# Router logits from raw rows, bias rows on TensorE, the next float as one product, and new queue orders

## The chip, the cores and the metric

The kernel runs on the 8 cores of one Trainium2 chip, each core on its own 256 of 2048 rows, with no exchange between cores. The time is the device time of the slowest core, in microseconds. Each core has TensorE (products and transposes), VectorE, ScalarE and GpSimd, which work through one queue of instructions each, in order, and wait for each other by semaphores.

## What is computed

Two decoder layers on x (4 batches x 512 rows x 128), with a context of 32 keys per batch. The reference, cut to what matters here:

```python
# layer 0
x = x + tanh(g_xattn[0]) * attention(layernorm(x), ctx, ctx, mask)     # 16 heads of 8, Wo, bo
xf = layernorm(x); Sm = softmax(xf @ Wr + br)                          # 2048 rows, 8 experts
G_t, idx_t = top_k(Sm.T, 256)                                          # every expert picks its 256 rows of 2048
x = x + tanh(g_ffn[0]) * sum_over_experts(G * (silu(xf[idx] @ W_up + b_up) @ W_down + b_down))
# layer 1
x = x + tanh(g_xattn[1]) * attention2(ctx, layernorm(x), mask2)
x = x + tanh(g_ffn[1]) * moe16_top4(layernorm(x))                      # gelu, 2 shared and 16 routed experts
```

The choice of an expert is over all rows of all batches, so each core computes attention and the router for all 2048 rows of layer 0, and everything behind the choice for its own 256 rows only.

## The kernel before

Rows lie in 16 tiles of 128, four tiles to a block of 512 rows, b = 0 to 3 (in layer 1 one block of 2 tiles). Each engine's order is written out by hand in `ORDER` as stages `name:a:b`. For attention: `LS` (VectorE's statistics, bn_stats and bn_aggr, and then GpSimd's rstd by an add and a power, L437 and L438), `LA` (XN = (X - mean) * rstd on VectorE, L388), `LN` (transposes of XN on TensorE, copied to XT by ScalarE), `Q`, `SM` (scores for the maxima, one per tile; VectorE reduces them, and after a block's last tile makes `nm`, two operations, L1047 and L1048), `NT` (transposes of `nm`), `ST` (scores, exp), `PV`, `WG`, `O` (projection; VectorE adds `XB` to the product and so writes X, L1074). `XB`, X plus the output bias, is made by GpSimd (`XB` stages, L456). `KP:0:b` are two GpSimd operations that spread the keys of block b over the heads (K_hi, K_lo, L377); `OP:n` are preparations on GpSimd: 4 and 1 scale Wo and biases, 5 issues two DMAs, 0 makes the keys of layer 1, 3 and 2 make the low parts of the expert weights (L491, L484). `V` are the values, `M0:0:b` the mask.

For the router: `LS:1:b`, `LA:1:b`, `LN:1:b` normalise again, `R0` gives logits (VectorE: LG, L1188), `RP` the probabilities P, their floating-point spacing UL by `spacing` (two operations, L1197 and L1198) and PX, which stands for P, or the next float upward where another core's row must win a tie; `TT` turns it to rows. `TU`, `CN` and `RK` rank the core's own rows; `P1`, `C1:b` pick a first pivot by `find` (a masked product and a reduction, L1268 and L1269) and count how many of each block lie above it; `chosen` (L1292) is the first result, `P2` and `C2` do the same again, `SE` selects. Then the experts (`UP0`, `DN`, `BD`) and layer 1 (`LN:2`, ..., `O:1`, `LN:3`, `R1`, `UP1`, `SG`, `DN1`).

`KW` are products of zeros on TensorE that nobody reads; each of the eight waits for a signal:

```python
idle_after = [(pool_const, IDLE, 4), (pool_const, IDLE, 8), (chosen_done, 1, 4),
              (pivot_done, 1, 6), (chosen_done, 2, 5), (experts0_done, 1, 3),
              (var_done[(2, 0)], 1, 5), (var_done[(3, 0)], 1, 5)]
```

Loads: SP's queue brings the constants in four parts (`EARLY`, `QUERY`, `MASKING`, `LATE`), the mask and X of blocks 1 to 3; ScalarE's queue brings X of block 0.

## Time and profile before

| | us |
|---|---|
| median of 3 runs (158.64 to 161.29) | 159.26 |
| the profiled execution, own time | 157.96 |
| its span, slowest core (others 153.0 to 155.5) | 156.2 |

In a timeline each line is an instruction or a run of equal ones; the bracket is how long the engine had been idle and who ended that. GpSimd is written POOL, VectorE DVE, ScalarE ACT, TensorE PE.

### The profile page before, as it was taken

How to read it: one execution, taken by the hardware profiler on the slowest of the kernel's cores; microseconds unless marked ns; L12 is line 12 of the kernel's file. 1: busy time of each engine (PE TensorE's matmuls, PEld its weight loads, DVE VectorE, ACT ScalarE, POOL GpSimd, SP SyncE). 2: the span in 40 equal slices, each digit the busy share in tenths (PEclk: the TensorE clock that was granted, in tenths of full speed). 3: DMA queues.
4: the chain of work that ended last, by engine and by line, in shares of the span. 5: the costliest groups of instructions: out<-in, count | busy, mean ns of one | idle time of the engine just before them, and what ended most of it. 6: DMA issues, size and time to landing. Idle time of an engine off the chain costs nothing. (4 is left out here: it accounts for less than half of the span.)

```text
span 156.2 us, 1902 instructions; the slowest of 8 cores (153.0 to 156.2 us)
## 1 busy us (share of the span) xinstructions
PE 113.9 (73%) x586; PEld 71.8 (46%) x586; DVE 103.6 (66%) x318; ACT 54.7 (35%) x112; POOL 37.0 (24%) x52
## 2 busy tenths in 40 slices
...
DMA packets 7481, 8.09 MB, mean 52 GB/s; under 512 B 454, under 2 KB 6670, under 8 KB 7439
## 3 DMA queue, kind: packets, MB, share of 16 engines
...
q8 instruction: 5, 0.08, 0.2%
...
## 5 line engine op out<-in xcount | busy, mean ns | idle before, releaser
L559 ACT ACTIVATE PT<-bank 128x512 f32<-128x512 f32 (+1 forms) x20 | 11.1, 555 | 24.5 <-PE bank L743 19.7
L437 POOL TENSOR_SCALAR vare<-mv 128x4 f32<-128x4 f32 (+1 forms) x10 | 2.5, 251 | 70.8 <-DVE mv L1016 70.8
L1039 DVE TENSOR_REDUCE mx<-bank 128x16 f32<-128x512 f32 x18 | 12.0, 682 | 8.0 <-PE bank L714 7.9
L388 DVE TENSOR_SCALAR XN<-X,mv,rstd 128x128 f32<-128x128 f32 x36 | 12.8, 419 | 4.9 <-issue 4.9
L537 ACT ACTIVATE XT<-bank 128x512 f32<-128x512 f32 (+1 forms) x10 | 5.5, 551 | 25.4 <-PE bank L673 25.4
L673 PE MATMUL bank<-W,XN 128*128 128x128 f32 x36 | 7.5, 319 | 8.8 <-DVE XN L388 8.6
L737 PE MATMUL bank<-Q_hi,K_hi 128*128 128x512 f32 (+1 forms) x20 | 13.3, 664 | 0.0
L723 PE MATMUL bank<-W,nm 128*32 128x128 bf16 x18 | 2.2, 254 | 13.3 <-DVE nm L1048 13.3
L874 PE MATMUL bank<-idle 128*128 128x512 bf16 x40 | 11.7, 436 | 0.0
L812 PE MATMUL bank<-wdn,MID 128*128 128x256 f32 (+1 forms) x48 | 11.2, 382 | 0.0
L673 PEld LDWEIGHTS bank<-W,XN 128*128 128x128 f32 x36 | 4.8, 147 | 13.1 <-issue 6.4
L438 POOL TENSOR_TENSOR rstd<-vare,minus_half 128x4 f32<-128x4 f32 (+1 forms) x10 | 9.7, 974 | 0.8
L1013 DVE BATCH_NORM_STATS2 stats<-X 128x6 f32<-128x128 f32 x36 | 7.9, 279 | 2.9 <-DMA X<-in_x 2.7
L456 POOL TENSOR_TENSOR XB<-X,W 128x512 f32<-128x512 f32 (+1 forms) x5 | 5.7, 1164 | 16.4 <-DVE X L1085 16.4
L713 PE MATMUL bank<-K_hi,Q_hi 128*128 128x512 f32 x18 | 9.2, 540 | 0.6 <-ACT Q_hi L546 0.6
L699 PE MATMUL bank<-XT,W 128*128 128x512 f32 (+1 forms) x10 | 6.9, 784 | 3.3 <-DVE Q_lo L1029 1.9
L812 PEld LDWEIGHTS bank<-wdn,MID 128*128 128x128 f32 (+1 forms) x48 | 8.7, 190 | 1.0
L738 PE MATMUL bank<-Q_hi,K_lo 128*128 128x512 f32 (+1 forms) x20 | 8.7, 433 | 0.0
L739 PE MATMUL bank<-Q_lo,K_hi 128*128 128x512 f32 (+1 forms) x20 | 8.6, 428 | 0.0
L723 PEld LDWEIGHTS bank<-W,nm 128*32 128x32 bf16 x18 | 1.3, 108 | 14.4 <-issue 13.3
L1048 DVE SCALAR_TENSOR_TENSOR nm<-mx,nm 128x64 bf16<-128x64 f32 (+1 forms) x5 | 7.4, 1490 | 0.2
L714 PE MATMUL bank<-W,shift 128*128 128x512 bf16 x18 | 7.5, 419 | 0.0
...
## 6 DMA issues: line engine op xcount, KB each, us to landing
...
```

What stands on the lines that cost most here:

```text
L388: eng.tensor_scalar(XN[:, n % DEPTH, j, :], X[:, t, :], mv[:, t, 0:1], rstd[:, t:t + 1], ALU.subtract, ALU.mult).then_inc(xn_done[n], 1)
L438: pool.tensor_tensor(rstd[:, t], vare[:, t], minus_half[:, 0:ln_tiles(a)], ALU.pow)\
L559: act.activation(PT[:, n % 2, c, 0:s], bank[k][:, 0:s], ACT.Exp).then_inc(read_out[k], 1)
L673: ins = pe.transpose(bank[TP][:, 128 * j:128 * j + 128], XN[:, n % DEPTH, j, :], ident)
L713: pe.matmul(bank[k][:], Q_hi[:, n % DEPTH, t], K_hi[:, at, :], start=True, stop=False)
L737: pe.matmul(o, K_hi[:, at, r], Q_hi[:, n % DEPTH, 0:s], start=True, stop=False)
L738: pe.matmul(o, K_lo[:, at, r], Q_hi[:, n % DEPTH, 0:s], start=False, stop=False)
L739: pe.matmul(o, K_hi[:, at, r], Q_lo[:, n % DEPTH, 0:s], start=False, stop=False)
L812: ins = pe.matmul(bank[k][:, 2 * D * (g % 2):2 * D * (g % 2) + 2 * D], MID[0:rows_in, NF * g + f, 128 * j:128 * j + 128], wdn[0:rows_in, f ...
L874: pe.matmul(bank[k][:], idle[:, 0:128], idle[:], start=True, stop=True)
L1013: ins = dve.bn_stats(stats[:, t0 + j, :], X[:, t0 + j, :])
L1039: dve.tensor_reduce(mx[:, t0 + j, :], bank[k][:].rearrange("p (h k) -> p h k", h=H), AX_X, ALU.max)\
```

## The change

It has these parts.

- **Next float.** `spacing` and UL go. The next float is reached by adding P * 1.25 * 2^-24; the factor is folded into the constant `before`.
- **Pivots.** `find` is one operation with an accumulated sum.
- **Raw rows to the router.** For b = 1 to 3, TensorE turns X itself (`turn_attended`), the weight is (I/128-centred) Wr, made once (`WR`), and VectorE multiplies the logits by rstd and then adds the bias: one more operation. `LA:1:1` to `LA:1:3` (four XN tiles each) are gone.
- **Bias on TensorE.** `XB` is gone. GpSimd splits the bias rows in three bf16 parts once (`split_biases`, six operations, each waiting for the one before), and each `O` begins with one product of a row of ones with them. VectorE adds to X.
- **rstd on ScalarE** (Ln, Exp) for `LS:0:0`, `LS:0:1`, `LS:1:3`, `LS:2:0`; the others stay on GpSimd.
- **Loads.** `EARLY` has Wq too; bias rows other than the values' go to `LATE`; the mask of block 0 and the 32 rows of `mask_rows` that it meets come first, by themselves (two memsets on VectorE clear the other rows); X of block 1 goes behind block 0 on ScalarE's queue.
- **Idle products** (`KW:n:place`, n products) wait only for their bank. There are 34 for 40: 12 ahead of `SM:0:0` as before, six in the middle, nine ahead of `LN:2`, three ahead of `NT:1`, none ahead of `O:1`, four ahead of `UP1`.
- **Orders** of all four engines are new. V:0:0 is ahead of LN:0:0 on TensorE; ScalarE counts nine of the own rows' sixteen and VectorE seven (eight and eight before).

The core of the diff (in the orders only the lines that are spoken of):

```diff
-P_SCALE, LEAST_P, LEAST_SPACING = 2.0 ** 64, 2.0 ** -66, 2.0 ** -120
-EXPONENT = 0x7F800000
+P_SCALE, LEAST_P = 2.0 ** 64, 2.0 ** -66
+NEXT_UP = 1.25 * 2.0 ** -24
...
-W_PARTS = [W_COLS[_n][0] for _n in ("ident", "wq0", "mask_rows", "wo0")] + [NW]
+W_PARTS = [W_COLS[_n][0] for _n in ("ident", "wv0", "shift_rows", "rows")] + [NW]
...
-        K:0:0 KW:0:0 LN:0:0 Q:0:0 V:0:0 KW:1:0 SM:0:0 SM:1:0 LN:0:1 Q:0:1 SM:2:0 SM:3:0 V:1:0 NT:0:0 SM:0:1 ST:0:0 K:1:0
...
+        K:0:0 V:0:0 KW:4:3 LN:0:0 Q:0:0 KW:8:17 SM:0:0 LN:0:1 Q:0:1 SM:1:0 SM:2:0 SM:3:0 V:1:0 SM:0:1 SM:1:1 NT:0:0
...
+        DN:2:0 DN:5:0 TT:0:3 DN:6:0 H1:0:0 DN:3:0 DN:7:0 H2:0:0 SE:0:0 BD:1:0 KW:3:32 KW:6:23 LN:2:0 Q:1:0 SM:4:0 SM:5:0
+        KW:3:45 NT:1:0 ST:1:0 PV:1:0 O:1:0 LN:3:0 R1:0:0 KW:4:55 UP1:0:0 TG:0:0 UP1:1:0 SG:1:0 SG:0:0 UP1:2:0 SG:3:0
...
-        K:0:0 LN:0:0 Q:0:0 LN:0:1 Q:0:1 ST:0:0 PV:0:0 K:1:0 LN:0:2 Q:0:2 ST:0:1 LN:1:0 R0:0:0 PV:0:1 LN:0:3 UP0:0:0
+        K:0:0 LS:0:0 LN:0:0 LS:0:1 Q:0:0 LN:0:1 Q:0:1 ST:0:0 PV:0:0 K:1:0 LN:0:2 Q:0:2 ST:0:1 WR:0:0 LN:1:0 LN:0:3
...
+        UP0:11:0 R0:0:1 ST:0:3 R0:0:2 TT:0:1 PV:0:3 TT:0:2 LN:1:3 LS:1:3 R0:0:3 TT:0:3 C2:0:0 BD:1:0 LS:2:0 LN:2:0 Q:1:0
...
-        LS:0:0 M0:0:0 LA:0:0 KS:0:0 LS:0:1 V:0:0 LA:0:1 LS:0:2 M0:0:1 Q:0:0 SM:0:0 SM:1:0 LS:0:3 SM:2:0 Q:0:1 SM:3:0
+        LS:0:0 LS:0:1 LA:0:0 M0:0:0 KS:0:0 V:0:0 LA:0:1 LS:0:2 Q:0:0 M0:0:1 SM:0:0 LS:0:3 SM:1:0 SM:2:0 Q:0:1 SM:3:0
+        SM:0:1 SM:1:1 NT:0:0 SM:2:1 M0:0:2 V:1:0 SM:3:1 LA:0:2 NT:0:1 WG:0:0 O:0:0 LS:1:0 Q:0:2 LA:1:0 LA:0:3 M0:0:3
...
+        C1:0:0 R0:0:2 RP:0:2 WG:0:3 O:0:3 C1:1:0 LS:1:3 C1:2:0 R0:0:3 RP:0:3 C1:3:0 P2:0:0 C2:0:0 SE:0:0 M1:0:0 BD:0:0
...
-        LS:0:0 LS:0:1 OP:1:0 LS:0:2 KP:0:1 OP:4:0 OP:5:0 KP:0:3 XB:0:0 XB:0:1 KP:0:2 OP:3:0 OP:0:0 LS:1:0 LS:0:3 LS:1:1
-        OP:2:0 XB:0:2 XB:0:3 LS:1:2 LS:1:3 XB:1:0 LS:2:0 LS:3:0""",
+        LS:0:2 KP:0:1 OP:4:0 OP:1:0 OP:5:0 KP:0:2 KP:0:3 LS:0:3 OP:0:0 OP:3:0 LS:1:0 LS:1:1 OP:2:0 LS:1:2 LS:3:0""",
...
+            first_mask = slice(W_COLS["mask_rows"][0], W_COLS["mask_rows"][0] + W_COLS["mask_rows"][1])
+            values_part = slice(W_PARTS[QUERY], first_mask.start)
             weights_part(EARLY)
-            weights_part(QUERY)
-            sp.dma_start(mask0[64:96, :], mask_t0).then_inc(mask_in[0], 16)
+            sp.dma_start(mask0[64:96, 0:S], mask_t0[:, 0:S]).then_inc(first_mask_in, 16)
+            sp.dma_start(W[64:96, first_mask], weights[64:96, first_mask]).then_inc(mask_rows_in, 16)
+            sp.dma_start(W[:, values_part], weights[:, values_part]).then_inc(w_in[QUERY], 16)
             weights_part(MASKING)
-            for b in range(1, B):
+            sp.dma_start(mask0[64:96, S:B * S], mask_t0[:, S:B * S]).then_inc(mask_in[0], 16)
+            for b in range(2, B):
...
-            def x_plus_bias(layer, b):
...
-                pool.tensor_tensor(XB[:, n % 2, 0:tiles, :], X[:, TB * b:TB * b + tiles, :],
-                                   spread(bo_g[layer], 1, tiles), ALU.add).then_inc(xb_done, 1)
+            def split_biases():
+
+                pool.wait_ge(pool_const, WO)
+                both = rows[:, 0:2 * D]
+                parts = bias_rows[:].rearrange("p a h -> p (a h)")
+                link(pool.tensor_copy(parts[0:96, :], both[0:96, :]))
+                link(pool.tensor_tensor(bias_rest[0:96, :], both[0:96, :], parts[0:96, :], ALU.subtract))
+                link(pool.tensor_copy(parts[32:64, :], bias_rest[32:64, :]))
+                link(pool.tensor_copy(parts[64:96, :], bias_rest[64:96, :]))
+                link(pool.tensor_tensor(bias_rest[64:96, :], bias_rest[64:96, :], parts[64:96, :], ALU.subtract))
+                pool.tensor_copy(parts[64:96, :], bias_rest[64:96, :]).then_inc(bias_rows_done, 1)
+                pool.wait_ge(bias_rows_done, 1)
...
-            act.dma_start(X[:, 0:TB, :], x_dram[:, 0:TB, :]).then_inc(x_in[0], 16)
+            for b in range(2):
+                t = slice(TB * b, TB * b + TB)
+                act.dma_start(X[:, t, :], x_dram[:, t, :]).then_inc(x_in[b], 16)
...
+            def rstd_of(a, b):
+                t = slice(TB * b, TB * b + ln_tiles(a))
+                tables("natural_log_exp_and_others")
+                act.wait_ge(var_done[(a, b)], 1)
+                logs[0] += 1
+                act.activation(vare[:, t], mv[:, t, 1], ACT.Ln, bias=eps[:, 0:1]).then_inc(log_done, 1)
+                act.wait_ge(log_done, logs[0])
+                act.activation(rstd[:, t], vare[:, t], ACT.Exp, scale=-0.5).then_inc(rstd_done[(a, b)], 1)
...
+            def turn_attended(b):
+
+                may_fill(pe, TP, "LN", 1, b)
+                is_read(pe, PQ, "O", 0, b)
+                for j in range(TB):
+                    ins = pe.transpose(bank[TP][:, 128 * j:128 * j + 128], X[:, TB * b + j, :], ident)
+                fill(TP)(ins)
+
+            def centre_router():
+
+                may_fill(pe, PQ, "WR")
+                pe.wait_ge(centre_done, 1)
+                pe.wait_ge(w_in[LATE], 16)
+                fill(PQ)(pe.matmul(bank[PQ][:, 0:E0], centre[:], w("wr0"), start=True, stop=True))
...
+                tiles = layer_tiles(layer)
+                pe.wait_ge(bias_rows_done, 1)
+                pe.matmul(bank[PQ][:, 0:D * tiles].rearrange("p (t h) -> p t h", t=tiles), one_rows[:],
+                          spread(bias_rows[:, layer, :], 1, tiles), start=True, stop=False)
+                for j in range(tiles):
                     ins = pe.matmul(bank[PQ][:, D * j:D * j + D], AT[:, n % DEPTH, 128 * j:128 * j + 128], wo[layer],
-                                    start=True, stop=True)
+                                    start=False, stop=j == tiles - 1)
                 fill(PQ)(ins)
...
-            idle_after = [(pool_const, IDLE, 4), (pool_const, IDLE, 8), (chosen_done, 1, 4),
...
-                pe.wait_ge(signal, value)
+            def idle_products(products, place):
+                may_fill(pe, k, "KW", products, place)
...
-                    ins = dve.tensor_tensor(x_of, bank[PQ][:, 0:D * tiles], xb_of, ALU.add)
+                    ins = dve.tensor_tensor(x_of, bank[PQ][:, 0:D * tiles], x_of, ALU.add)
                 else:
-                    ins = dve.scalar_tensor_tensor(x_of, bank[PQ][:, 0:D * tiles], g_tanh[:, 2:3], xb_of, ALU.mult,
+                    ins = dve.scalar_tensor_tensor(x_of, bank[PQ][:, 0:D * tiles], g_tanh[:, 2:3], x_of, ALU.mult,
                                                    ALU.add)
...
+                    dve.wait_ge(rstd_done[(1, b)], 1)
+                    dve.tensor_tensor(LG[:, t, :], raw, spread(rstd[:, t], 2, E0), ALU.mult).then_inc(read_out[PQ], 1)
+                    is_read(dve, PQ, "R0", b)
+                    link(dve.tensor_tensor(LG[:, t, :], LG[:, t, :], bias, ALU.add))
...
-            def spacing(out, value):
-
-                link(dve.tensor_scalar(out.bitcast(I32), value.bitcast(I32), EXPONENT, None, ALU.bitwise_and))
-                link(dve.tensor_scalar(out, out, 2.0 ** -23, LEAST_SPACING, ALU.mult, ALU.max))
...
-                spacing(UL[:, t, :], P0[:, t, :])
-
-                link(dve.tensor_tensor(PB[:, t, :], UL[:, t, :], w("before").rearrange("p (t e) -> p t e", t=NT)[:, t, :],
+
+                link(dve.tensor_tensor(PB[:, t, :], P0[:, t, :], w("before").rearrange("p (t e) -> p t e", t=NT)[:, t, :],
                                        ALU.mult))
...
-                    dve.tensor_copy(UX[:], spread(UL[:, 0:OT, :], 3, NG_OWN)).then_inc(ux_done, 1)
+                    dve.tensor_scalar(UX[:], spread(P0[:, 0:OT, :], 3, NG_OWN), NEXT_UP, None, ALU.mult).then_inc(ux_done, 1)
...
-                spacing(ulv[:], pv[:])
+                link(dve.tensor_scalar(ulv[:], pv[:], NEXT_UP, None, ALU.mult))
...
-                link(dve.scalar_tensor_tensor(found, rank_row[:], wanted, TAB[:, 0:OWN], ALU.is_equal, ALU.mult))
-                return dve.tensor_reduce(pivot[half][:], found, AX_X, ALU.add)
+                return dve.scalar_tensor_tensor(found, rank_row[:], wanted, TAB[:, 0:OWN], ALU.is_equal, ALU.mult,
+                                                accum_out=pivot[half][:])
...
```

## Rows read from the trace of the kernel before

**Rows 1.** Head of the page: span, then busy time of each engine with its share.

```profile
span 156.2 us, 1902 instructions; the slowest of 8 cores (153.0 to 156.2 us)
...
PE 113.9 (73%) x586; PEld 71.8 (46%) x586; DVE 103.6 (66%) x318; ACT 54.7 (35%) x112; POOL 37.0 (24%) x52
```

**Rows 2.** Busy time by stretch: us, each engine, granted clock, DMA share, GB/s.

```profile
27.40:33.20 5.80, 0.00 (x0) 0.00 (x0) 5.80 (x2) 0.00 (x0) 5.78 (x7) 0.52 1.02 293
33.20:84.00 50.80, 43.17 (x214) 25.44 (x214) 41.91 (x113) 25.91 (x53) 15.83 (x17) 0.85 0.03 10
84.00:100.30 16.30, 15.11 (x97) 10.31 (x96) 10.83 (x43) 9.63 (x18) 1.26 (x2) 1.00 0.00 1
100.30:112.30 12.00, 10.33 (x53) 8.14 (x52) 8.22 (x33) 0.87 (x3) 1.27 (x2) 1.00 0.00 0
```

**Rows 3.** Timeline, head: start us, us, engine, line, operation, [idle <-releaser].

```profile
27.37 5.81 DVE L1048 SCALAR_TENSOR_TENSOR nm<-mx,nm 128x64 bf16<-128x64 f32 x1
...
27.60 1.06 POOL L377 TENSOR_TENSOR K_hi<-W,kcol_hi 128x512 fp32r<-128x512 f32 x1
...
29.61 2.47 POOL L456 TENSOR_TENSOR XB<-X,W 128x512 f32<-128x512 f32 x2
...
33.05 1.04 POOL L377 TENSOR_TENSOR K_lo<-W,kcol 128x512 fp32r<-128x512 f32 x1
...
33.32 0.58 PE L723 MATMUL bank<-W,nm 128*32 128x128 bf16 x4 [8.54 <-DVE nm L1048]
...
34.48 3.10 POOL L491 TENSOR_TENSOR wup_lo<-TAB,wup_hi 128x1364 fp32r<-128x1364 f32 x1 [0.39 <-DMA wup_hi<-in_w_up]
...
34.50 3.92 DVE L388 TENSOR_SCALAR XN<-X,mv,rstd 128x128 f32<-128x128 f32 x4
```

**Rows 4.** Timeline of the first 20 us, VectorE.

```profile
8.08 0.87 DVE L1013 BATCH_NORM_STATS2 stats<-X 128x6 f32<-128x128 f32 x4 [2.72 <-DMA X<-in_x]
...
11.38 1.11 DVE L388 TENSOR_SCALAR XN<-X,mv,rstd 128x128 f32<-128x128 f32 x4
...
17.58 0.69 DVE L1178 TENSOR_TENSOR VB<-bank,W 128x512 f32<-128x512 f32 x1 [2.09 <-PE bank L690]
```

**Rows 5.** Timeline around 46 and 75 us, VectorE and GpSimd.

```profile
46.49 1.00 DVE L1048 SCALAR_TENSOR_TENSOR nm<-mx,nm 128x64 bf16<-128x64 f32 x1
...
75.08 2.53 POOL L456 TENSOR_TENSOR XB<-X,W 128x512 f32<-128x512 f32 x2
...
75.08 1.32 DVE L1261 TENSOR_TENSOR rank<-rank,near 128x16 f32<-128x16 f32 x1
...
76.44 1.45 DVE L1262 TENSOR_TENSOR RX<-rank,W 128x256 bf16<-128x256 f32 x1
```

**Rows 6.** Timeline of VectorE, from X of block 3 to chosen.

```profile
100.26 0.69 DVE L1074 TENSOR_TENSOR X<-bank,XB 128x512 f32<-128x512 f32 x1 [1.01 <-PE bank L776]
...
104.84 0.74 DVE L1285 TENSOR_SCALAR_CACHE_REDUCE unread_d<-TAB,pivot 128x512 bf16<-128x512 f32 x1
...
105.50 0.08 DVE L1285 DVE_READ_ACCUMULATOR unread_d<-TAB,pivot 128x1 f32 x1
...
107.22 0.19 DVE L1188 TENSOR_TENSOR LG<-bank,W 128x32 f32<-128x32 f32 x1 [0.46 <-PE bank L784]
...
109.03 0.18 DVE L1197 TENSOR_SCALAR UL<-P 128x32 int32<-128x32 int32 x1
...
111.98 0.16 DVE L1292 TENSOR_TENSOR chosen<-ahead,missing 128x1 bf16<-128x1 f32 x1
```

**Rows 7.** Timeline of VectorE, second pivot and first normalisation of layer 1.

```profile
113.29 0.42 DVE L1269 TENSOR_REDUCE pivot<-BU 128x1 f32<-128x256 f32 x1
...
121.92 0.60 DVE L388 TENSOR_SCALAR XN<-X,mv,rstd 128x128 f32<-128x128 f32 x2 [1.21 <-issue]
```

**Rows 8.** Costliest groups of the page: busy us, mean ns of one | idle before.

```profile
L874 PE MATMUL bank<-idle 128*128 128x512 bf16 x40 | 11.7, 436 | 0.0
```

More of the change, by code:

```diff
@@ L137, in use @@
     def use(k, *key):
-        uses[k][key] = len(uses[k])
+        uses[k][key] = len([other for other in uses[k] if other[0] != "KW"])
     for name, a, b in stages:
-        if name == "LN":
+        if name == "KW":
+            uses[b % 10][(name, a, b)] = len([key for key in uses[b % 10] if key[0] != name])
+        elif name == "LN":
             use(TP, name, a, b)
@@ L315, in build @@
         bo_g = [rows[:, D * layer:D * layer + D] for layer in range(2)]
-        bv = [rows[:, 2 * D + E0 + D * layer:3 * D + E0 + D * layer] for layer in range(2)]
+        bv = [w("bv0"), rows[:, 2 * D + E0:3 * D + E0]]
         x_dram = x.rearrange("(t p) h -> p t h", p=128)
@@ L360, in build @@
         IDLE, HALF, BK, WO = range(1, 5)
-        BO1, UP1_LO = range(1, 3)
+        UP1_LO = 1
         def keys_at(layer, b):
@@ L495, in _ @@
             pool.memset(idle[:].bitcast(I32), 0).then_inc(pool_const, 1)
+            pool.memset(bias_rows[:].bitcast(I32), 0)
+            link(pool.memset(one_rows[:].bitcast(I32), 0))
+            for part in range(3):
+                link(pool.memset(one_rows[32 * part:32 * part + 1, :], 1.0))
             pool.memset(no_key[:], NO_KEY_SUM)
+            pool.memset(eps[:], LN_EPS)
             pool.memset(minus_half[:], -0.5).then_inc(pool_const, 1)
@@ L857, in select @@
                 fill(PQ)(ins)
[L860 to L872 removed]
+            def idle_products(products, place):
+                k = place % 10
+                pe.wait_ge(pool_const, IDLE)
+                may_fill(pe, k, "KW", products, place)
                 for _ in range(products):
@@ L941, in _ @@
                     values(a)
+                elif name == "LN" and a == 1 and b > 0:
+                    turn_attended(b)
                 elif name == "LN":
                     turn(a, b)
+                elif name == "WR":
+                    centre_router()
                 elif name == "Q":
@@ L1486 @@
             "ctxT": context[batches].reshape(B * SK, D).T,
-            "before": on_rows(np.repeat(tile < tile[0], E0).astype(f32)),
+            "before": on_rows(np.where(np.repeat(tile < tile[0], E0), NEXT_UP, 0.0).astype(f32)),
         }
```

120 lines of the change are left out of this document (57 added, 63 removed).

## Prediction, made before the changed kernel had run

> **What bounds the kernel now.** I read the page's head first: TensorE is busy for 73% of the span and VectorE for 66%, so neither is full, and the order in which the four queues wait for each other counts more than any one engine's total [rows 1]. Next, the busy time by stretch. From 27.4 to 33.2 us TensorE and ScalarE do nothing, VectorE and GpSimd are both "busy" for all of it, and the clock granted to TensorE falls to 0.52 [rows 2]. From 33.2 to 100.3 us TensorE has 58.3 us of work in 67.1 us (43.2 + 15.1) and VectorE 52.7 us (41.9 + 10.8): both nearly full, TensorE the fuller [rows 2]. From 100.3 to 112.3 us VectorE waits in a chain [rows 2].
>
> The timeline then says what the dead stretch is. One small operation of VectorE, the second half of `nm` for block 0 (L1048), is written down with 5.81 us, from 27.37 to 33.18. Its normal length is some 0.2 us. Beside it GpSimd runs K_hi, K_lo, two XB sums, K_hi and K_lo without a pause (of these six the first, the sums and the last are shown), and TensorE's `NT:0:0` (L723) cannot begin before 33.32 [rows 3]. The same is seen at 34.50 (four XN tiles take 3.92 us where four take 1.11 at 11.38 [rows 4], while GpSimd makes wup_lo for 3.10 us [rows 3]) and at 76.44 (rank and RX take 1.32 and 1.45 us while GpSimd does two XB sums [rows 5]). So an operation of VectorE that works from SBUF stands still while GpSimd works, and GpSimd's long runs are paid by VectorE. The last thing read is the serial chain of the router's last block, from X at 100.95 to `chosen` at 112.14 [rows 6].
>
> **Part 1, the head (up to the first NT).** X of block 0 is there at 8.08 [rows 4]. The change sends block 1 behind it on ScalarE's queue and puts its statistics ahead of block 0's normalisation. Bounds for block 1's arrival: no wait at all (9.4 us, when VectorE is free) and as long again as block 0 needed on that queue (about 5.5 us more, 13.5). As the SP queue has less ahead of it, I take 11.3; with 1.25 us of statistics the XN of block 0 begin at 12.5 instead of 11.38: 1.1 us later. Block 0's rstd goes to ScalarE, but it is hidden behind that. From XN to `nm` VectorE needed 27.37 - 11.38 = 16.0 us. Of this 2.1 us was waiting for the values' bank at 17.58 [rows 4], which goes, as V:0:0 is now ahead of LN:0:0; 1.25 us of statistics has moved forward and 0.4 us of mask comes in. So `nm` begins at 12.5 + 13.1 = 25.6 us, where it began at 27.37.
>
> How long is it held then? GpSimd's new order after its LS:0:2 is one pair of keys (2.1 us), the two scalings (1.2), then six operations on the bias rows, which I price from the 1.25 us of an XB sum of 512 columns [rows 3] at about 3.4 us with the semaphore between each two; then two DMA issues, and two pairs of keys, 4.2 us. By this the bias rows run from about 24.5 to 27.9. No hold ends `nm` at 26.1, a hold through the bias rows at about 28, a hold through both pairs of keys at 33.7. Against 33.18 that is -7.1, -5.2 and +0.5 us. I take 28, as each bias operation waits for the one before and the keys' run does not begin until the issues are done: **-5.0 us**, ends -7.1 and +0.5. The hold of wup_lo (2.8 us in XN) stays: its data and its work are unchanged.
>
> The Trainium skill, "SBUF — State Buffer", § SBUF: two separate sides, states that the port pair that VectorE shares with GpSimd is an exclusive lock, taken for a whole instruction by whichever begins first. By that rule alone `nm` would have got in after one GpSimd operation of some 1 us and the head would give -5.8 or more; the row shows it held through five, so the trace agrees with the lock and not with its release at the next instruction, and the sum goes by the row.
>
> **Part 2, the middle (33 to 101 us).** What VectorE loses as work: eight XN tiles of blocks 1 and 2 at 0.28 us [rows 4], 2.2; the two spacing operations of blocks 0 to 2 and of pv, eight at 0.22 with the step to the next [rows 6], 1.7; one reduction of a pivot, 0.4 [rows 7]; less two added LG operations, 0.4. What it loses as holds: no XB, so some 2.2 us of rank and RX (2.77 us, of which about 0.6 is work), and perhaps the hold of `nm` of block 1 (1.00 at 46.49 and as much ahead of it, 1.4 in all above its work) if layer 1's keys no longer fall beside it [rows 5]. Together 7.5 us. What TensorE gains: four bias products and six idle ones at 11.7/40 = 0.29 us [rows 8] and the small `WR`, 3.1 us. If VectorE decided everywhere this gives -7.5, if TensorE did, +3.1. TensorE is the fuller one, but its idle 8.8 us and its mean clock of 0.85 up to 84 us [rows 2] are themselves the echo of late VectorE results, so the truth lies between: **-2.5 us**, about the middle of the two. GpSimd's shorter list is worth nothing more, since it waits most of that time.
>
> **Part 3, the tail.** X of block 3 to `chosen` is 11.2 us now. Until LG at 107.22 it is statistics, GpSimd's add and power, four XN, transposes, copy and products: 6.3 us [rows 6]. After the change TensorE turns X itself while VectorE does one count, the statistics and the second count: two counts of 0.74 us with their reads and sums, about 1.9, and 1.25 of statistics [rows 4, 6], 3.15 us; the transposes, copy and products need 2.9 beside it. That is -3.1. One more LG operation is +0.2, two spacings less are -0.4: -3.3. The second pivot in one operation saves the reduction of 0.42 and pays an accumulator read of 0.08 [rows 6]: -0.35 [rows 7]. The rstd of layer 1's first normalisation on ScalarE is two short operations, about 0.55 us, for the 1.21 us that VectorE sits idle before XN at 121.92 [rows 7]: -0.65. The bias product ahead of O:1 stands behind its wait: +0.15. Before UP1 four idle products stand for five: -0.4, at the mean of 436 ns [rows 8]. Sum -4.6; I take **-4.5**, the other end is -3.3 (if clock and idle products give nothing).
>
> **Sum.** -5.0 - 2.5 - 4.5 = -12.0. The profiled execution took 157.96 us (its span of 156.2 and 1.8 around it), which gives 146.0. The median of the runs shown is 1.3 us above that execution: **147.3 us**.
>
> **The rivals.**
> - *The head's gain is eaten by new holds.* The two pairs of keys now stand right where VectorE wants `M0:0:2`, the values of layer 1 and `nm` of block 1. For it: five GpSimd operations in a row did hold one VectorE operation [rows 3]. Against it: they then hold block 1's work, not block 0's. Head +0.5 in place of -5.0: -6.5 in all, 152.8 us.
> - *Everything VectorE gives up counts.* Head -7.1, middle -7.5, tail -4.6: -19.2, 140.1 us. For it: the low clock of the middle follows the stalls [rows 2]. Against it: the added products, and TensorE is the fuller.
> - *TensorE decides.* Holds as in the first rival, middle +3.1, tail -3.3: 0.3 us more, 159.6 us, no change. For it: 15.1 us busy in the 16.3 before 100.3 [rows 2]. Against it: the tail is latency with TensorE waiting.
> - *Slower: the clock.* The idle products no longer wait for a signal and so may run ahead of the gaps that they were meant to fill. Work of TensorE takes twice as long at 1.2 GHz as at 2.4. To end over 2% slower, the 12.0 us and another 3.2 must be lost: about 15 us of work now at full rate must run at the lower level, which is the whole stretch from 84 to 100.3 us (15.1 us busy at 1.00 [rows 2]): some 163 us. For it: 0.52 was granted right behind the one long gap. Against it: that gap is what the change shortens.
>
> **How the numbers follow.** The forecast 0.54, eaten holds 0.20, all of it 0.12, TensorE decides 0.08, the clock 0.06. The forecast's own range is 144 to 151. The range of 141 to 154 takes in the eaten holds and leaves out the best case's end and the last two, some 2 in 10. Faster by over 2% (below 156.1; 2% is about what a measurement of this kernel tells from no change) are the first three, 0.86; within 2% 0.08; slower 0.06.
>
> **What would show it.** Right: L1048's first instance well under 5.8 us and the first NT at 26 to 29 us; X of block 3 about 7.5 us earlier; from there to `chosen` some 8 us; the XN of layer 1 about 0.6 us behind their statistics. Wrong: block 1's statistics waiting for their DMA beyond 13 us; a VectorE operation of several us beside the keys of blocks 2 and 3; ScalarE late with an rstd because of its other work; a granted clock under 0.9 behind 84 us; or TensorE without a gap in the middle and X of block 3 hardly earlier.

## The result, and the profile after

| | before | changed |
|---|---|---|
| median of the runs of one comparison, us | 158.95 (157.27 to 161.29) | 141.32 (139.99 to 142.72) |
| profiled execution, own time, us | 157.96 | 140.5 |
| its span, us | 156.2 | 138.3 |

The ratio is 0.8855, with a 95% interval of 0.871 to 0.900. The forecast of 147.3 is 6 us too high: the time stands at the very low end of the range of 141 to 154 and outside the forecast's own 144 to 151. In the span it is -17.9 us where the sum had -12.0. The ratios are formed from executions in which neither half of the chip ran slower at a lower clock, of which i_all has none; for b_wait, no_idle, u_norm12, u_norm_fill, i_wait_ls3 and i_idle they leave no firm verdict, so that their ratios are given as measured, and of no_idle's profile only the undisturbed cores 0 to 3 are read.

Head of the page after; the rows of slices are busy tenths of 40 equal parts of the span ([rows 1] has the head of before).

```profile
span 138.3 us, 1889 instructions; the slowest of 8 cores (134.1 to 138.3 us)
...
PE 108.9 (79%) x587; PEld 70.9 (51%) x587; DVE 86.9 (63%) x300; ACT 57.2 (41%) x123; POOL 30.3 (22%) x51
...
PE   0209778897698988689999998989696992399992
...
PEclk9999999999999999959999999999999599555999
```

VectorE is busy 16.7 us less, of which a part is time in which it stood still, and TensorE 5.0 us less though it issues one product more.

Busy time by stretch after. The cuts are the first `NT`, X of blocks 0 to 3 written, and the end of the experts of layer 0; columns as in [rows 2].

```profile
0.00:25.30 25.30, 13.12 (x48) 7.32 (x49) 18.64 (x63) 6.61 (x12) 8.87 (x26) 1.00 0.86 223
25.30:37.20 11.90, 9.60 (x59) 5.64 (x59) 7.55 (x17) 4.56 (x8) 10.36 (x14) 1.00 0.66 178
37.20:52.40 15.20, 14.01 (x81) 8.66 (x81) 10.84 (x37) 8.20 (x15) 4.80 (x4) 1.00 0.00 0
52.40:71.70 19.30, 17.22 (x87) 10.09 (x87) 15.49 (x51) 14.38 (x36) 4.05 (x5) 0.91 0.01 2
71.70:86.60 14.90, 14.55 (x95) 10.56 (x95) 9.07 (x38) 8.98 (x18) 1.26 (x2) 1.00 0.00 1
86.60:101.70 15.10, 13.25 (x77) 11.03 (x76) 11.88 (x49) 5.34 (x15) 0.00 (x0) 1.00 0.01 1
101.70:138.30 36.60, 27.12 (x145) 17.63 (x143) 13.44 (x51) 9.11 (x22) 0.95 (x2) 0.81 0.02 4
```

The same stretches of before:

```profile
0.00:33.20 33.20, 12.85 (x44) 6.95 (x44) 23.40 (x61) 5.71 (x8) 15.99 (x27) 0.92 0.83 223
33.20:48.10 14.90, 12.50 (x62) 7.13 (x62) 11.30 (x17) 4.51 (x8) 6.78 (x6) 0.84 0.09 31
48.10:63.10 15.00, 14.30 (x76) 8.80 (x77) 11.19 (x38) 8.01 (x14) 2.54 (x4) 0.89 0.00 0
63.10:84.40 21.30, 16.76 (x79) 9.62 (x78) 19.82 (x60) 13.68 (x33) 6.51 (x7) 0.84 0.01 2
84.40:101.00 16.60, 15.40 (x98) 10.83 (x98) 11.10 (x44) 9.35 (x18) 1.26 (x2) 1.00 0.00 1
```

So the first `NT` comes 8.0 us earlier (33.3 to 25.3), the way from there to X of block 3 is 6.4 us shorter (67.7 to 61.3), and the rest 3.5 us shorter (55.2 to 51.7).

These are readings of the slowest core of each. The head differs from core to core by more than most effects below: the first `NT` starts at 30.9 to 33.7 us on the eight cores before (mean 32.2) and at 23.3 to 27.2 after (mean 24.7), so the gain of the head is 7.5 us over all cores. The way from there to X of block 3 is steadier, 66.2 to 69.4 us before and 60.2 to 62.8 after.

Timeline of the head after (start, us, engine, line, operation); it answers to [rows 3] and [rows 4].

```profile
9.86 0.87 DVE L1060 BATCH_NORM_STATS2 stats<-X 128x6 f32<-128x128 f32 x4 [1.42 <-DMA X<-in_x]
...
23.56 0.67 POOL L461 TENSOR_TENSOR bias_rest<-W,bias_rows 96x256 f32<-96x256 f32 x1
...
24.74 0.39 POOL L463 CAST bias_rows<-bias_rest 32x256 bf16<-32x256 f32 x1
24.76 0.44 DVE L1095 SCALAR_TENSOR_TENSOR nm<-mx,nm 128x64 bf16<-128x64 f32 x1
...
25.21 0.66 POOL L464 TENSOR_TENSOR bias_rest<-bias_rest,bias_rows 32x256 f32<-32x256 f32 x1
...
25.30 0.38 PE L768 MATMUL bank<-W,nm 128*32 128x128 bf16 x4
```

Block 1's statistics begin at 9.86. The second half of `nm` takes 0.44 us: it begins 0.02 us behind a cast of the bias rows and ends 0.01 us ahead of the next bias operation, which waits for that cast. So it stood for one short operation and no longer.

VectorE from X of block 3 on, after ([rows 6] and [rows 7]).

```profile
85.89 0.69 DVE L1119 TENSOR_TENSOR X<-bank,X 128x512 f32<-128x512 f32 x1 [1.41 <-PE bank L825]
...
89.77 0.19 DVE L1241 TENSOR_TENSOR LG<-bank,rstd 128x32 f32<-128x32 f32 x1 [0.19 <-PE bank L833]
...
94.33 0.16 DVE L1339 TENSOR_TENSOR chosen<-ahead,missing 128x1 bf16<-128x1 f32 x1
...
95.51 0.08 DVE L1315 DVE_READ_ACCUMULATOR BU<-rank_row,target,TAB 128x1 f32 x1
...
103.26 0.60 DVE L398 TENSOR_SCALAR XN<-X,mv,rstd 128x128 f32<-128x128 f32 x2 [0.66 <-DVE mv L1063]
```

From X to `chosen` 7.9 us (11.2 before); the logits stand 3.2 us behind X.

### The profile page after: what moved, and what is told of

It reads as the page before. It is cut to its first block and busy times, and to the rows that moved or that the text cites. A ratio compares the mean times of both kernels' runs of the same rounds, so it can differ in the third digit from the quotient of the medians.

```text
span 138.3 us, 1889 instructions; the slowest of 8 cores (134.1 to 138.3 us)
## 1 busy us (share of the span) xinstructions
PE 108.9 (79%) x587; PEld 70.9 (51%) x587; DVE 86.9 (63%) x300; ACT 57.2 (41%) x123; POOL 30.3 (22%) x51
## 3 DMA queue, kind: packets, MB, share of 16 engines
q1 hardware_dynamic: 5839, 6.05, 16.7%
## 5 line engine op out<-in xcount | busy, mean ns | idle before, releaser
L451 POOL TENSOR_SCALAR vare<-mv 128x4 f32<-128x4 f32 (+1 forms) x6 | 1.4, 234 | 82.1 <-DVE mv L1063 82.1
L572 ACT ACTIVATE PT<-bank 128x512 f32<-128x512 f32 (+1 forms) x20 | 11.1, 556 | 16.7 <-PE bank L788 11.3
L861 PE MATMUL bank<-wdn,MID 128*128 128x256 f32 (+1 forms) x48 | 11.5, 385 | 0.0
L782 PE MATMUL bank<-Q_hi,K_hi 128*128 128x512 f32 (+1 forms) x20 | 11.2, 558 | 0.4 <-ACT MID L592 0.4
L398 DVE TENSOR_SCALAR XN<-X,mv,rstd 128x128 f32<-128x128 f32 x24 | 6.7, 339 | 4.3 <-POOL rstd L452 2.1
L717 PE MATMUL bank<-W,XN 128*128 128x128 f32 x24 | 5.0, 321 | 4.8 <-DVE XN L398 3.9
L1109 DVE TENSOR_TENSOR AT<-bank,AT 128x512 f32<-128x512 f32 (+1 forms) x5 | 3.2, 638 | 8.4 <-ACT AT L585 8.4
L743 PE MATMUL bank<-XT,W 128*128 128x512 f32 (+1 forms) x10 | 5.0, 582 | 2.9 <-ACT XT L550 2.1
L717 PEld LDWEIGHTS bank<-W,XN 128*128 128x128 f32 x24 | 3.5, 162 | 6.8 <-issue 5.2
L788 PE MATMUL bank<-shift,W 128*128 128x512 bf16 x16 | 6.5, 406 | 0.0
L1203 DVE TENSOR_TENSOR HG<-bank,HG 128x256 f32<-128x256 f32 x8 | 3.1, 421 | 4.9 <-PE bank L956 4.9
L452 POOL TENSOR_TENSOR rstd<-vare,minus_half 128x4 f32<-128x4 f32 (+1 forms) x6 | 5.9, 992 | 0.5
```

Of the source, the lines that this page charges most:

```text
L398: eng.tensor_scalar(XN[:, n % DEPTH, j, :], X[:, t, :], mv[:, t, 0:1], rstd[:, t:t + 1], ALU.subtract, ALU.mult).then_inc(xn_done[n], 1)
L572: act.activation(PT[:, n % 2, c, 0:s], bank[k][:, 0:s], ACT.Exp).then_inc(read_out[k], 1)
L717: ins = pe.transpose(bank[TP][:, 128 * j:128 * j + 128], XN[:, n % DEPTH, j, :], ident)
L782: pe.matmul(o, K_hi[:, at, r], Q_hi[:, n % DEPTH, 0:s], start=True, stop=False)
L861: ins = pe.matmul(bank[k][:, 2 * D * (g % 2):2 * D * (g % 2) + 2 * D], MID[0:rows_in, NF * g + f, 128 * j:128 * j + 128], wdn[0:rows_in, f ...
```

## The experiments

Each was timed in three rounds beside the kernel before. The theories of the expectations: V, what VectorE gives up in work and holds comes off the time in full; P, TensorE's pace hides a part of it; R, a held VectorE operation is let in where GpSimd waits for a semaphore; later C, the low clock behind a stall costs more than the stall. The first question was the head: is it the work that GpSimd lost, or only that its operations now wait for each other?

**b_wait: the kernel before, with waits alone.** GpSimd waits on the semaphore of each key operation (blocks 1 to 3) and of each XB sum before it goes on. No work is taken away or moved.

```diff
-                    place_keys(pool, 0, b)
+                    for k, (out, col) in enumerate(((K_hi, kcol_hi), (K_lo, kcol))):
+                        pool.tensor_tensor(...).then_inc(keys_done[at], 1)
+                        pool.wait_ge(keys_done[at], k + 1)
...
                                    spread(bo_g[layer], 1, tiles), ALU.add).then_inc(xb_done, 1)
+                pool.wait_ge(xb_done, n + 1)
```

> The kernel before, with one addition: GpSimd waits for each of its own key and XB operations before it begins the next. No work is taken away. Theory R (a VectorE operation is held over a run of GpSimd operations that follow each other without a wait, and gets in where GpSimd waits for a semaphore): L1048 for block 0 falls from 5.8 us to 1.1 us or less, the first NT begins some 4.5 us earlier, and the end comes some 4 us earlier, about 154.5 us against 158.6. Theory L (what holds it is the GpSimd work as such; only less work beside it helps): still 5.8 us, and the end 0.3 us later for the waits.

Measured 151.48 us, ratio 0.957 (0.950 to 0.963). Timeline of its head:

```profile
26.00 0.80 DVE L1053 TENSOR_SCALAR nm<-mx 128x64 bf16<-128x64 f32 x1
...
26.83 0.22 DVE L1054 SCALAR_TENSOR_TENSOR nm<-mx,nm 128x64 bf16<-128x64 f32 x1
27.07 1.06 POOL L509 TENSOR_TENSOR K_hi<-W,kcol_hi 128x512 fp32r<-128x512 f32 x1
27.20 0.38 PE L729 MATMUL bank<-W,nm 128*32 128x128 bf16 x4 [3.20 <-DVE nm L1054]
```

The hold of 5.8 us is gone and `NT` starts 6.1 us earlier; the span falls by 6.6 (156.2 to 149.6), so what the head gives goes to the end whole. That is over a third of the change's gain, from waits alone. One detail goes against the wording of theory R. `nm` is not let in at a wait here: it is over at 27.05, just before K_hi begins at 27.07. In the kernel before it began as long ahead of K_hi (0.23 us) and stood all the same, on every core. The waits do not abolish holds either: the four XN tiles behind it take 4.63 us here, 0.79 to 1.44 each, beside K_lo, the XB sums and K_hi.

**u_bias and ub_wait: the changed kernel with X plus bias on GpSimd again**, without and with those waits.

```diff
-                pe.matmul(bank[PQ]..., one_rows[:], spread(bias_rows[:, layer, :], 1, tiles), start=True, stop=False)
...
-                    split_biases()
+                if name == "XB":
+                    x_plus_bias(a, b)
```

> The changed kernel with X plus bias on GpSimd again (XB behind the keys of block 3, and two more behind OP:2), without the bias products. Theory H (GpSimd's runs of SBUF operations are paid by VectorE): the run from 28.3 to 32.5 us grows by 2.5 us, nm of block 1 is held that much longer, and rank and RX are held again for some 2 us; less five products of 0.3 us: 143 to 146 us. Theory P (TensorE's work decides): the products gone are worth 1.3 us and the holds are absorbed, 140 us.

> The changed kernel with X plus bias on GpSimd again, as in u_bias (149.1 us, nm held 5.62 us), and with GpSimd waiting for each of its own key and XB operations. Theory R: nm of block 0 takes under 1.2 us, and the end is at 143 us or less, since then only the work of the XB sums stands against the five bias products. Theory L: as u_bias, 149 us.

Measured 149.10 (0.942, 0.938 to 0.946) and 142.43 (0.900, 0.894 to 0.906). Head of u_bias, then of ub_wait:

```profile
25.35 5.62 DVE L1096 SCALAR_TENSOR_TENSOR nm<-mx,nm 128x64 bf16<-128x64 f32 x1
25.61 1.06 POOL L386 TENSOR_TENSOR K_hi<-W,kcol_hi 128x512 fp32r<-128x512 f32 x1
...
29.63 2.47 POOL L469 TENSOR_TENSOR XB<-X,W 128x512 f32<-128x512 f32 x2
```

```profile
26.36 1.04 POOL L524 TENSOR_TENSOR K_lo<-W,kcol 128x512 fp32r<-128x512 f32 x1
26.43 1.05 DVE L1102 SCALAR_TENSOR_TENSOR nm<-mx,nm 128x64 bf16<-128x64 f32 x1
27.48 1.04 POOL L524 TENSOR_TENSOR K_hi<-W,kcol_hi 128x512 fp32r<-128x512 f32 x1
```

In the first, `nm` stands through five of the run of six and ends at 30.97, just behind the start of the second XB sum, the last of the run. In the kernel before it ended likewise at 33.18, 0.13 us behind the start of the sixth, K_lo. In the second it begins 0.07 us behind K_lo and is done when K_lo is: one operation's length. On its seven other cores `nm` came just ahead of this run and took 0.22 to 0.23. So having the bias on TensorE is worth 7.8 us as it stands, and 1.1 us once GpSimd waits, which is within the noise (0.900 and 0.886, intervals overlap).

**x1_sp: X of block 1 on SP's queue again.**

```diff
-            for b in range(2):
+            for b in range(1):
                 act.dma_start(X[:, t, :], x_dram[:, t, :]).then_inc(x_in[b], 16)
...
-            for b in range(2, B):
+            for b in range(1, B):
```

> The changed kernel with X of block 1 loaded on SP's queue behind the masks and weights, as before, instead of behind X of block 0 on ScalarE's; its statistics still stand ahead of block 0's XN. If block 1's arrival sets the head as the forecast had it, its statistics begin well after 9.9 us (12 to 15 us) and the whole kernel comes later by that much: 144 to 146 us. Rival (the head is set by the weights or the masks): 141.3.

Measured 140.84 (0.885, 0.877 to 0.892): no difference. Its timeline:

```profile
11.42 0.87 DVE L1060 BATCH_NORM_STATS2 stats<-X 128x6 f32<-128x128 f32 x4 [1.89 <-DMA X<-in_x]
...
12.62 1.08 DVE L398 TENSOR_SCALAR XN<-X,mv,rstd 128x128 f32<-128x128 f32 x4
```

The forecast's 11.3 and 12.5 us are met here, and so is its 25.6: the second half of `nm` begins at 25.58, and the first `NT` at 26.11 for 25.30. X of blocks 0 and 1 are still 0.8 us later than in the changed kernel (38.06 and 53.14 for 37.25 and 52.38). From there to X of block 2 it takes 18.3 us on all eight cores, where four cores of the changed kernel, the slowest among them, take 19.3 to 19.5 at a mean clock of 0.91; this makes up for the late start.

**u_norm: blocks 1 to 3 normalised again for the router; u_norm2: the same with LN:1:2 behind UP0:11; u_norm12: blocks 1 and 2 only.**

```diff
-                elif name == "LN" and a == 1 and b > 0:
+                elif name == "LN" and a == 1 and b == 3:
                     turn_attended(b)
...
-                    route_logits(b, ("R0", b), wr0_centred[:] if b > 0 else w("wr0"), E0, 1)
+                    route_logits(b, ("R0", b), wr0_centred[:] if b == 3 else w("wr0"), E0, 1)
```

This is u_norm12; in u_norm and u_norm2 no block is turned raw. LA:1:1 and LA:1:2 (and LA:1:3) are back in VectorE's order.

> The changed kernel with one part undone: blocks 1 to 3 are normalised again ahead of the router (LA:1:1 to LA:1:3 are back, the logits come from XN, one LG operation instead of two). Theory V (every microsecond taken off VectorE ahead of the choice comes off the end): eight XN tiles of blocks 1 and 2 cost 2.2 us in the middle and the chain from X of block 3 to chosen is 3.1 us longer: 141.3 becomes 146.6 us. Theory P (in the middle VectorE's work is hidden; what was gained there is TensorE fed without gaps): only the chain behind X of block 3 is longer, 144.4 us, and X of block 3 is ready at the same time, 86.6 us.

> As u_norm (blocks 1 to 3 normalised again ahead of the router, 152.8 us), but the transposes of block 2 (LN:1:2) moved behind R0:0:1 and UP0:11 on TensorE and behind R0:0:1 on ScalarE, near where the kernel before had them. If the 8 us that u_norm lost between X of block 2 and X of block 3 came from TensorE's queue standing behind those transposes, 4 to 5 of them come back: 148 us. If they came from VectorE's four more XN tiles and their wait for rstd, it stays at 152 to 153 us.

> The changed kernel with blocks 1 and 2 alone normalised again for the router (eight XN tiles; their logits from XN); block 3 still goes to TensorE as raw rows, so the chain behind the last X is as in the changed kernel (7.9 us to chosen). Theory A (terms add up as in the forecast: 2.2 us of XN in the middle, the rest of the 11.5 us in block 3's chain and ahead of it): about 143.5 us. Theory C (the stall of TensorE ahead of LN:1:2 and the low clock behind it carry most): X of block 2 to X of block 3 about 22 us in place of 14.9, and 148 to 150 us.

Measured 152.81 (0.965, 0.961 to 0.969), 153.07 (0.966, 0.956 to 0.972) and 150.08 (0.944, 0.938 to 0.951). Both theories missed u_norm by 6 us or more. Of its 11.5 us, block 3 is 2.7 by the difference of the two medians, near the 3.1 that the prediction's tail gave it, and in the traces X to `chosen` takes 10.8 us for 7.9; blocks 1 and 2 are 8.8, for 2.2 us of VectorE's work. They fall between X of block 2 and X of block 3, which lie 14.9 us apart in the changed kernel and 23.0 in both u_norm and u_norm12. In u_norm2 they lie 20.2 apart, but X to `chosen` then takes 13.7 us: the later place of LN:1:2 moves a part of the cost behind X of block 3 and saves nothing. Where the time goes is in u_norm's timeline of TensorE:

```profile
75.72 1.00 PE L717 MATMUL bank<-W,XN 128*128 128x128 f32 x4 [3.14 <-DVE XN L398]
77.62 1.71 PE L833 MATMUL bank<-W,XT 128*128 128x8 f32 x8
```

TensorE stands 3.14 us for XN of block 2 (X, statistics, GpSimd's rstd, four tiles), and the eight products of the router behind it take 1.71. In the changed kernel the turning of raw rows (L702) has no such gap, and the eight products take 0.95; in u_norm the clock is down:

```profile
71.87 0.63 PE L702 MATMUL bank<-W,X 128*128 128x128 f32 x4
...
73.05 0.95 PE L833 MATMUL bank<-wr_centred,XT 128*128 128x8 f32 x8
```

**u_norm_fill: u_norm with 12 products of zeros ahead of LN:1:2 and 8 ahead of LN:1:3.** It tells the stall from the clock behind it.

```diff
-        ... O:0:2 UP0:8:0 UP0:7:0 LN:1:2 ...
-        ... DN:0:0 TT:0:2 O:0:3 DN:1:0 LN:1:3 ...
+        ... O:0:2 UP0:8:0 UP0:7:0 KW:12:87 LN:1:2 ...
+        ... DN:0:0 TT:0:2 O:0:3 DN:1:0 KW:8:97 LN:1:3 ...
```

> The changed kernel with blocks 1 to 3 normalised again (the run that took 152.8 us), and 12 products of zeros ahead of LN:1:2 and 8 ahead of LN:1:3, in the places where TensorE stood 3.14 and 2.5 us waiting for XN. No work is taken away. Theory C (the stall costs little by itself; it is the low clock granted behind it, 0.50 to 0.62 from 76 to 88 us, that costs): the granted clock stays at 1.00 from 76 to 88, X of block 2 to X of block 3 falls from 23.0 to about 18.5 us, and the time to about 148. Theory D (VectorE's and GpSimd's added work decides): the clock may rise but X of block 3 comes at 95 us as before, and the time stays at 152 to 153.5.

Measured 148.09 (0.926, 0.915 to 0.938), as theory C had it. Busy time from 72 to 88 us, first u_norm, then u_norm_fill:

```profile
72.00:76.00 4.00, 0.86 (x7) 0.63 (x5) 3.40 (x16) 1.10 (x3) 1.26 (x2) 1.00 0.00 0
76.00:88.00 12.00, 12.00 (x48) 9.02 (x47) 3.92 (x17) 5.05 (x9) 0.00 (x0) 0.57 0.00 1
```

```profile
72.00:76.00 4.00, 4.00 (x25) 2.56 (x25) 3.51 (x13) 2.34 (x6) 0.89 (x2) 1.00 0.00 0
76.00:88.00 12.00, 11.47 (x72) 7.45 (x71) 6.37 (x26) 6.51 (x13) 0.38 (x1) 1.00 0.01 1
```

X of blocks 2 and 3, u_norm and then u_norm_fill:

```profile
71.68 0.69 DVE L1119 TENSOR_TENSOR X<-bank,X 128x512 f32<-128x512 f32 x1 [0.28 <-PE bank L825]
...
94.64 0.69 DVE L1119 TENSOR_TENSOR X<-bank,X 128x512 f32<-128x512 f32 x1 [1.41 <-PE bank L825]
```

```profile
72.93 0.69 DVE L1120 TENSOR_TENSOR X<-bank,X 128x512 f32<-128x512 f32 x1 [0.28 <-PE bank L826]
...
91.35 0.69 DVE L1120 TENSOR_TENSOR X<-bank,X 128x512 f32<-128x512 f32 x1 [1.41 <-PE bank L826]
```

With the gap filled the granted clock stays at 1.00, and 72 products run in the 12 us in place of 48. From X of block 2 to X of block 3 it takes 22.96 us in u_norm, 18.42 in u_norm_fill and 14.86 in the changed kernel. So of the 8.1 us that u_norm adds there, 4.5 are the clock behind the gap; the 3.6 left are of the size of the stall of 3.1 and VectorE's work, and those two were not told apart. X to `chosen` is 10.8 us in both, so the eight products ahead of LN:1:3 gain nothing. The medians give 4.7 us for the fill; the ratios, 0.965 and 0.926, each against the kernel before on its own chip, would give 6.1. The Trainium skill, "TensorE: Matmul & The Clock Gate", § Terms, puts the penalty of a throttled time at that time multiplied by the missing share of the clock: 12 us at 0.57 make some 5.2 us as an estimate, and the runs agree with 4.5 in the traces and 4.7 by the medians.

**no_idle: the changed kernel without its 34 idle products** (all `KW` taken out of TensorE's order).

> The changed kernel without any of its 34 idle products. If these keep the granted clock up: a lower level from the head on or behind the choice, 2 to 6 us longer, 143 to 147 us. If they are only work in TensorE's way (the 6 in the middle and the 4 ahead of UP1 are on its path): 1.5 to 3 us shorter.

Measured 150.39 (0.951, 0.942 to 0.959): they earn 9 us. On cores 0 to 3, X of block 3 is written at 85.9 to 87.1 us, where the eight cores of the changed kernel have 83.6 to 87.4, but the spans are 141.1 to 145.9 us against 134.1 to 138.3. The means, 86.5 and 85.7 for X, 144.0 and 136.8 for the spans, say that 0.8 us is earned up to X of block 3, the six products of the middle included, and the rest behind it.

**u_arith, u_rstd: two operations of spacing and the separate reduction again; every rstd on GpSimd again.**

```diff
+                spacing(UL[:, t, :], P0[:, t, :])
...
-                return dve.scalar_tensor_tensor(found, rank_row[:], wanted, TAB[:, 0:OWN], ..., accum_out=pivot[half][:])
+                link(dve.scalar_tensor_tensor(found, rank_row[:], wanted, TAB[:, 0:OWN], ALU.is_equal, ALU.mult))
+                return dve.tensor_reduce(pivot[half][:], found, AX_X, ALU.add)
```

> The changed kernel with the spacing by two operations and the pivot by product and reduction again. Theory V: 1.5 us of spacing and 0.4 us of pivot in the middle, 0.44 and 0.35 in the tail: 144.0 us. Theory P: the tail's 0.8 alone, 142.1 us, X of block 3 unmoved.

> The changed kernel with every rstd on GpSimd again. Both theories: 0.55 us more behind the first statistics of layer 1; the rstd of block 3 (LS:1:3) takes 1.35 us instead of 0.65 but lies beside a count of 0.8 and two sums, so about 0.2; in the head block 0's rstd is hidden by the statistics of block 1 and that of block 1 by the keys. 142.1 us. If the head was bound by rstd as well, XN of block 1 begins 0.6 us later and the end is 142.7.

Measured 142.68 (0.901, 0.894 to 0.907) and 142.24 (0.899, 0.893 to 0.906): +1.4 and +0.9, and the intervals of both overlap that of the changed kernel. In u_arith X of block 3 is 1.0 us later, but its first `NT`, ahead of all of this arithmetic, is 2.0 us later (27.29 for 25.30), which is the difference between cores named above. From `NT` to X of block 3 it takes 60.3 us (61.3 in the changed kernel): the middle does not feel the spacing. From X to `chosen` it takes 8.4 for 7.9 us. That is theory P. In u_rstd X to `chosen` takes 8.3 us, and the XN of layer 1 idle 1.21 us again.

**u_all: the changed orders, loads and idle products with all the old arithmetic** (the four edits above together).

> The changed kernel's queue orders, loads and idle products with all four pieces of arithmetic put back: X plus bias on GpSimd, blocks 1 to 3 normalised for the router, spacing and the pivot's reduction, every rstd on GpSimd. Theory S (the pieces add up, 11.5 + 7.8 + 1.4 + 0.9 above 141.3): 163 us, above the kernel before, so the orders alone would be a loss of some 4 us with the old arithmetic. Theory O (each piece ends the same stalls and low clock, so that they overlap, and orders and loads are worth some 2 us): 155 to 158 us.

Measured 167.42 (1.053, 1.044 to 1.062). Neither theory had this: the arithmetic is worth 26.1 us in the new orders (the four edits alone add up to 21.6), and orders, loads and idle products together lose 8.2 us with the old arithmetic. So they hang together. Its window from 80 to 105 us has a mean clock of 0.62. Which of the new positions is bad for the old arithmetic is not shown; LN:1:2 by itself is not it (u_norm2). The other half of this comparison, the new arithmetic in the old orders, was not run, so how much of the gain needs the new orders stays open.

**i_wait_ls3, i_idle, i_all, i_all2: can what is left be bought?** First: waits between key operations and LS:3:0 on ScalarE. Second: 20 more idle products in layer 1. Third: both. Fourth: both, with eight ahead of UP1:0:0 in place of four and two each ahead of SM:0:3 and UP0:4:0.

```diff
-        ... KW:6:23 LN:2:0 Q:1:0 SM:4:0 SM:5:0 KW:3:45 NT:1:0 ST:1:0 PV:1:0 O:1:0 LN:3:0 R1:0:0 KW:4:55 UP1:0:0 ...
+        ... KW:6:23 LN:2:0 KW:1:33 Q:1:0 KW:2:43 SM:4:0 SM:5:0 KW:3:45 NT:1:0 ST:1:0 PV:1:0 KW:6:92 O:1:0 KW:11:102 LN:3:0
+        R1:0:0 KW:8:55 UP1:0:0 ...
```

> The changed kernel with a wait of GpSimd for each of its own key operations of blocks 1 to 3, and the rstd of LS:3:0 on ScalarE. Theory R (a VectorE operation is let in where GpSimd waits for a semaphore): nm of block 1 at 31.7 takes 0.25 in place of 0.82 us; and XN of LS:3:0 idles 0.6 us less: 140.2 us in all. The rival (block 1's nm is covered by TensorE's other work and the rstd was hidden): 141.3, no change.

> The changed kernel with 20 products of zeros more in layer 1: 1 ahead of Q:1:0, 2 ahead of SM:4:0, 6 ahead of O:1:0, 11 ahead of LN:3:0. Theory C: the clock of 0.51 to 0.60 from 116 to 127.4 us and of 0.55 from 106.4 to 110.2 goes back to 1.00; of the 6.4 and 3.7 us of work there about 3 and 1.5 come back, less 0.7 for what the products delay: 137.5 us. Rival Q (the products only stand in the queue and the clock does not follow them): 142 us.

> The changed kernel with GpSimd's waits between key operations and LS:3:0 on ScalarE (139.96 us alone) and the 20 idle products of layer 1 (140.85 us alone). If both count: 139.4 us; theory C has low clock left only behind 123 us, where the second run had 0.50 from 124 to 133 us. Rival (the low clock is only moved from one stretch to the next): 140 us.

> As the run before, and with four products more ahead of UP1:0:0 (8 in place of 4) and 2 each ahead of SM:0:3 and UP0:4:0, where TensorE stood 0.7 and 0.6 us ahead of a clock of 0.57 in 60 to 64 us. Theory C: 60 to 64 and 124 to 133 us come back to 1.00, worth 1.5 and 3.5 us less 0.8 of added products: 135.5 us. Rival (the low clock is only moved): 139.5 to 140.

Measured 139.96 (0.882, 0.874 to 0.891), 140.85 (0.883, 0.873 to 0.894), i_all 144.5 without a verdict, and 139.01 (0.873, 0.864 to 0.882). Layer 1 from 116 us on, in the changed kernel, i_idle and i_all2:

```profile
116.00:128.00 12.00, 8.41 (x35) 6.11 (x34) 5.50 (x27) 3.95 (x9) 0.95 (x2) 0.57 0.00 1
```

```profile
116.00:121.00 5.00, 3.58 (x21) 2.09 (x18) 2.52 (x12) 1.66 (x3) 0.90 (x2) 1.00 0.00 0
121.00:127.40 6.40, 5.20 (x23) 4.04 (x24) 2.51 (x13) 2.86 (x9) 0.00 (x0) 0.69 0.01 3
127.40:138.30 10.90, 9.02 (x45) 6.86 (x45) 2.97 (x8) 0.72 (x2) 0.00 (x0) 0.71 0.04 12
```

```profile
116.00:128.00 12.00, 10.49 (x59) 6.33 (x58) 6.37 (x30) 4.84 (x12) 0.00 (x0) 1.00 0.01 2
```

In i_idle, on the core shown, which is the slowest and so sets the time, the low clock moved behind the next gap, ahead of UP1; on the seven others the clock is 0.91 or more from 116 us to 137. In i_all2, which fills that gap too and also has the waits and LS:3:0 of the first run, it is 1.00 to the end. The first two are not told apart from the changed kernel: all three intervals overlap. The forecast of 135.5 for i_all2 was 3.5 too low; which of its terms failed was not tested. As the intervals overlap, the changed kernel and i_all2 were timed again on one chip, in five rounds:

> The changed kernel itself once more, on the same chip and beside the next run, to have both against the same executions of the kernel before: 141.3 us, ratio 0.885, as measured; the profile shows nm of block 0 at under 0.7 us for both its operations, nm of block 1 with 0.8 for its first, and a clock under 0.7 somewhere in 116 to 128 us.

> The version with GpSimd's waits between key operations, LS:3:0 on ScalarE and 28 more idle products (139.0 us, ratio 0.873), against the changed kernel on the same chip. If it is a real gain: its ratio 0.010 to 0.015 below that of the changed kernel in the same call, with a clock of 0.98 or more over the span. Rival (the difference lay between the calls): the same ratio within 0.004.

The changed kernel 142.27 as the median of all its executions, ratio 0.889 (0.884 to 0.894); i_all2 again 139.24, ratio 0.875 (0.871 to 0.879). The intervals don't touch: this version beats both kernels, against the changed one by 1.4% of the time before. Which of its three edits did it is not shown.

## Why the prediction was right and wrong

Two steps failed, the hold of `nm` in the head and the size of the middle; the third, in the tail, missed by 1.0 us the other way.

- **Head, -5.0; measured -8.0 (7.5 over all cores): the step that failed is the hold of `nm`.** It set "a hold through the bias rows at about 28" beside "No hold ends `nm` at 26.1" and took 28, as the rows of before showed a hold through five operations. But the text itself said that each bias operation waits for the one before, which is the difference: 2.4 us were foretold from the start of `nm`'s second half to its end, and 0.44 were measured. That is 2.0 us. The other 0.8 is the start, 24.76 for 25.6, from block 1's arrival (9.86 for 11.3); x1_sp, where it arrives at 11.42, has the 25.6 and shows that the end of the kernel does not move with it.
- **The lock rule** (the Trainium skill, "SBUF — State Buffer", § SBUF: two separate sides: for the whole instruction, whoever starts first) was set aside for the changed kernel on the strength of a row of before. The changed kernel, b_wait and ub_wait agree with it where a semaphore wait stands between GpSimd's operations (0.44 us beside one cast, 1.05 beside one K_lo); u_bias does not where none does (5.62 us). The forecast had both halves and applied the wrong one.
- **Middle, -2.5; measured -6.4: the step that failed is the price of the echo.** "About the middle of the two" between -7.5 and +3.1 had nothing behind it. The order of things was right (the clock of 0.85 as "the echo of late VectorE results"), but it was given no price: three of the middle's four stretches now have 1.00 (one of four before). What the runs showed in its place is the size of such an echo: the term of eight XN tiles, priced at 2.2 us, is worth 8.8 in the new order, since TensorE waits for the last of them and then runs slow. That is a price in the new order and not a share of the 6.4. By stretches the gain of 6.4 is 3.0, -0.2, 2.0 and 1.7 us. The 3.0, from `NT` to X of block 0, are not the held XN (3.92 us for 1.11): three cores of before had no such hold and still needed 14.0 to 15.1 us there. No run takes these parts apart, so their causes stay open. The +3.1 of added products was not seen: no_idle puts the idle products up to X of block 3 at a gain of 0.8 us and no cost, and the bias products were not priced alone. The holds of rank and RX did go, and `nm` of block 1 kept one (0.82 us in its first half).
- **wup_lo, "stays": half right.** XN is no longer held beside it. Instead GpSimd's rstd stands behind wup_lo (37.60 to 40.76), and XN starts 2.15 us late; the price is of the same size.

```profile
42.17 2.14 DVE L398 TENSOR_SCALAR XN<-X,mv,rstd 128x128 f32<-128x128 f32 x8 [2.15 <-POOL rstd L452]
```

- **Tail, -4.5; measured -3.5.** X to `chosen` -3.3, foretold -3.3, and by the mechanism foretold: the logits stand 3.2 us behind X, foretold 3.15. From `chosen` to the XN of layer 1 it is -1.0, foretold -1.0 (rstd -0.55 of -0.65). What failed lies behind that XN: foretold -0.25 (bias product and "four idle products stand for five: -0.4"), measured +0.8 (34.3 to 35.0). The stretch from 116 to 128 us has a clock of 0.57. A low clock ahead of UP1 was there before too, but shorter:

```profile
138.00:145.00 7.00, 6.42 (x27) 4.57 (x26) 3.69 (x20) 3.39 (x7) 0.00 (x0) 0.59 0.00 0
```

  Rival "the clock" blamed missing signals, by which the idle products might run off early. The trace does not show that: they stand in the same places behind the scores and behind the router. What differs is their number, three for five at `NT:1`, none for four ahead of `O:1` and four for five ahead of `UP1`; i_idle, with more of them there, has 1.00 in 116 to 121. That there would be none ahead of `O:1` was known, and the forecast put no cost to it; that this is the cause was not tested by itself.
- **The rivals.** "Everything VectorE gives up counts", at 0.12, came nearest: 140.1, with -7.1, -7.5 and -4.6 for -8.0, -6.4 and -3.5. In the head it had the right step, no hold. In the middle it is near by luck: its reason, that VectorE's microseconds count one for one, fails in u_norm (8.8 for 2.2) and in u_arith (nothing in the middle). Eaten holds and "TensorE decides" were wrong about a head that the pairs of keys did not touch. The rival "the clock" read 0.52 as granted behind the long gap; its row is the gap itself, 27.4 to 33.2 us.
